# Moving the value projections and a pair's query tiles into the first steps of an attention loop

### What does this kernel compute?

```python
q = (x @ Wq + bq).reshape(B, T, Hh, d)
k = (x @ Wk + bk).reshape(B, T, Hh, d).transpose(0, 2, 1, 3)
v = (x @ Wv + bv).reshape(B, T, Hh, d).transpose(0, 2, 1, 3)
p = (pos_emb @ Wp + bp).reshape(pos_emb.shape[0], P, Hh, d).transpose(0, 2, 1, 3)
q_u = (q + pos_bias_u).transpose(0, 2, 1, 3)
q_v = (q + pos_bias_v).transpose(0, 2, 1, 3)
matrix_bd = jnp.matmul(q_v, p.transpose(0, 1, 3, 2))
matrix_bd = rel_shift(matrix_bd)[:, :, :, :T] * scale
scores = jnp.matmul(q_u, k.transpose(0, 1, 3, 2)) * scale + matrix_bd
attn = jax.nn.softmax(scores.astype(jnp.float32), axis=-1).astype(x.dtype)
out = jnp.matmul(attn, v)
...
return out @ Wo + bo
```

### Which lines change?

The value projection of a pair of sequences and one query tile move, on TensorE and on VectorE, from the list of early work to the steps 0 to 3 of the loop, one of each per step. The query tiles now take their banks in turn with the raw groups of the loop. The wait for the query tiles ahead of the first scores goes; the one ahead of group 32 stays.

```diff
--- before.py
+++ after.py
@@ -861,7 +861,6 @@
     LAST = QUARTERS - 1
     DVE_COPIES = N - s.B
     EW = s.TP
-    VALUES_AFTER = range(HALF - 1, FIRST - 4, 4)
     RESIDUAL_BESIDE = (N - 8,)
     ADDED_LATE = 2
     WHOLE = s.H - 2
@@ -1022,14 +1021,17 @@
             return range(min(FIRST + HALF * half + first, ALL_GROUPS), min(FIRST + HALF * half + end, ALL_GROUPS))
 
         early = [(RAW, q) for q in range(HALF)]
-        for i, kind in enumerate((KEYS, KEYS, QUERIES, QUERIES)):
-            early += [(kind, 2 * (i % 2) + j) for j in range(2)]
-            early += [(RAW, q) for q in range(HALF + 4 * i, HALF + 4 * (i + 1))]
+        for i in range(FIRST // s.CHUNK - CHUNKS):
+            if i < 2:
+                early += [(KEYS, 2 * i + j) for j in range(2)]
+            early += [(RAW, q) for q in range(HALF + s.CHUNK * i, HALF + s.CHUNK * (i + 1))]
         jobs = []
         for n in range(N):
             jobs += [(RAW, q) for q in raw_groups(n)]
             if key_tile(n) is not None:
                 jobs.append((KEYS, key_tile(n)))
+            if n < 4:
+                jobs.append((QUERIES, n))
 
         block = ctx.enter_context(nc.Block())
 
@@ -1174,6 +1176,8 @@
                         raw(beside[i])
                 if key_tile(n) is not None:
                     place_keys(key_tile(n))
+                if n < 4:
+                    place_queries(n)
 
             def project_values(p):
                 wait(pe, v_copied, 4 * p)
@@ -1240,15 +1244,14 @@
 
             for kind, number in early:
                 (place_queries, place_keys, raw)[kind](number)
-                if kind == RAW and number in VALUES_AFTER:
-                    project_values(VALUES_AFTER.index(number))
             wait_copied(pe, FIRST)
             pe.wait_ge(keys_copied, 4)
-            pe.wait_ge(queries_copied, 4)
             scores(0)
             for n in range(N + 4):
                 if n + 1 < N:
                     scores(n + 1)
+                if n < s.PAIRS:
+                    project_values(n)
                 if 2 <= n < N + 2:
                     turn_weights(n - 2)
                 if 4 <= n < N + 4:
@@ -1420,18 +1423,16 @@
             nc.vector.tensor_reduce(bias_rows[:, :], ident[:, BIAS_ROW:PARTS:STEP], AX_X, ALU.add).then_inc(ones_summed, 1)
             dve.wait_ge(ones_summed, 1)
             for kind, number in early:
-                if kind == QUERIES:
-                    copy_queries(number)
                 if kind == RAW and number % 3 == 1:
                     copy_raw(number)
-                if kind == RAW and number in VALUES_AFTER:
-                    copy_v(VALUES_AFTER.index(number))
             for n in range(N + 5):
                 if n < N:
                     add_positions(n)
                 if 1 <= n < N + 1:
                     invert(n - 1)
-
+                if n < s.PAIRS:
+                    copy_queries(n)
+                    copy_v(n)
                 if n - 5 in COPIED_AFTER:
                     copy_values(n - 5)
                 if 3 <= n < DVE_COPIES + 3:
```

### What did one profiled run look like?

The page is one execution under the profiler, slowest core; times in us unless marked ns, Lnnn a source line. Parts: engine busy times, 40 slices in busy tenths (PEclk is TensorE's granted clock), DMA queues, the critical chain, the costliest instruction groups (busy, mean ns, idle before and its releaser), DMA issues.

```text
span 301.8 us, 5604 instructions; the slowest of 8 cores (296.2 to 301.8 us)
## 1 busy us (share of the span) xinstructions
PE 271.3 (90%) x1762; PEld 200.3 (66%) x1762; DVE 216.8 (72%) x599; ACT 166.4 (55%) x476; POOL 106.2 (35%) x129
## 2 busy tenths in 40 slices
PE   2999999999999999659698899999899998999980
PEld 2777978888888888534475566666566665666750
DVE  3669699999974003396728469979786879989864
ACT  2262740033030002359554899898989897957762
POOL 8300000004000000331190478547855594655510
PEclk9999999999999999987969579999999999999996
DMA  7980845151000000000479999999999999994013
GB/s 162 264 301 10 244 173 211 60 209 46 3 1 1 2 0 0 1 0 2 139 197 260 255 321 310 298 317 327 265 282 329 325 282 308 291 261 130 1 48 91
DMA packets 40949, 50.75 MB, mean 168 GB/s; under 512 B 2904, under 2 KB 38584, under 8 KB 39992
## 3 DMA queue, kind: packets, MB, share of 16 engines
q1 hardware_dynamic: 40396, 50.14, 56.1%
q10 hardware_dynamic: 524, 0.25, 0.4%
HBM read 28.35 MB, written 18.86 MB: 156 GB/s over the span
## 4 chain that ended last, share of the span: by engine, by line
PE 24%; DMA 8%; DVE 6%; ACT 5%; POOL 4%; issue 3%; SPq 0%; DVEq 0%; ACTq 0%; POOLq 0%
DMA bd<-scratch_scores 8%; PE e_p L1197 7%; PE o_p L1215 6%; PE s_p L1168 5%; ACT e_sb L1286 3%; POOL e_sb L1114 2%; PE raw_p L1152 2%; POOL q_rows L1099 1%; PE o_p L1184 1%; ACT raw_sb L1272 1%; DVE x_neg L1354 1%; PE raw_p L1134 1%; DVE q_stack L1417 1%; DVE y L1367 1%; PE raw_p L1237 1%
## 5 line engine op out<-in xcount | busy, mean ns | idle before, releaser
L1114 POOL TENSOR_TENSOR e_sb<-e_sb,inverse 128x504 f32<-128x504 f32 x64 | 65.7, 1031 | 51.6 <-DVE inverse L1343 51.5
L348 PE MATMUL gram_p<-x_parts 128*128 128x512 f32 (+1 forms) x312 | 77.7, 357 | 0.0
L1286 ACT ACTIVATE e_sb<-x_neg,neg_max 128x252 f32<-128x252 f32 x128 | 63.8, 504 | 14.2 <-DVE neg_max L1354 12.7
L348 PEld LDWEIGHTS gram_p<-x_parts 128*128 128x128 f32 x312 | 58.4, 188 | 10.6 <-issue 1.3
L1354 DVE CUSTOM_DVE_ANT_0 x_neg<-s_p,bd 128x252 f32<-128x252 f32 x128 | 48.1, 414 | 11.8 <-DMA bd<-scratch_scores 6.8
L1197 PE MATMUL e_p<-ident,e_sb 128*128 128x128 f32 x256 | 42.5, 290 | 3.9 <-DVE e_t L995 2.3
L995 DVE COPY e_t<-e_p 128x512 f32<-128x512 f32 x56 | 38.2, 683 | 9.0 <-PE o_p L1215 7.0
L351 PE MATMUL gram_p<-x_parts 128*128 128x512 f32 x104 | 41.1, 395 | 0.0
L1215 PE MATMUL o_p<-e_t,v_sb 128*32 128x128 f32 x512 | 40.7, 281 | 0.2 <-ACT e_t L995 0.2
L1272 ACT ACTIVATE raw_sb<-raw_p 128x272 f32<-128x272 f32 x110 | 37.1, 391 | 6.9 <-PE raw_p L1134 6.9
L1197 PEld LDWEIGHTS e_p<-ident,e_sb 128*128 128x128 f32 x256 | 28.8, 144 | 14.6 <-issue 5.6
(11 more groups left out here) (177 smaller groups left out, 346.4 us busy)
## 6 DMA issues: line engine op xcount, KB each, us to landing
scratch_scores<-raw_sb SPq DMA_DIRECT2D x32, 544.0 KB, 6.9
bd<-scratch_scores SPq DMA_DIRECT2D x32, 504.0 KB, 8.1
x_raw<-in_x_chunks SPq DMA_DIRECT2D x4, 1536.0 KB, 8.5
q_stack<-parts SPq DMA_DIRECT2D x18, 128.0 KB, 5.9
x_raw<-in_x_chunks SPq DMA_DIRECT2D x2, 768.0 KB, 9.6
x_raw<-in_x_chunks SPq DMA_DIRECT2D x1, 1280.0 KB, 12.6
x_in<-in_x_own SPq DMA_DIRECT2D x4, 256.0 KB, 8.9
p_stack<-pos_parts SPq DMA_DIRECT2D x24, 32.0 KB, 1.8
```

The costliest lines, as they stand in the source:

```text
L348: nc.tensor.matmul(gram_p[bank][:, 0:2 * lags * s.D], high, data[:, t + lag:t + lag + lags, :, :].rearrange("p t a c -> p (t a c)"), start ...
L1114: nc.gpsimd.tensor_tensor(data, data, inverse[:, n % E_SLOTS, :].unsqueeze(2).to_broadcast([s.TT, 2, s.T]), ALU.mult).then_inc(normed, 1)
L1286: nc.scalar.activation(e_sb[:, n % E_SLOTS, a, 0:s.T], x_neg[:, n % 2, a, :], ACT.Exp, scale=-1.0, bias=neg_max[:, n % 2, a:a + 1], accum_ ...
```

### How long did it take before?

| | |
|---|---|
| median of 3 runs | 306.01 us |
| profiled execution, its own time | 303.61 us |
| its span, slowest core (core 1) | 301.8 us |
| TensorE, VectorE, ScalarE, GpSimd busy | 90%, 72%, 55%, 35% |
| 147.8 to 164.1 us (ahead of the loop): TensorE busy, granted clock, DMA share | 15.12 of 16.30 us, 0.79, 0.72 |
| 164.1 to 180 us (first steps): granted clock, DMA share | 0.68, 1.00 to 1.09 |
| 180 to 240 us: DMA share | 1.04 to 1.06 |
| copy of one query tile to `q_stack`, VectorE, 128x512 | 0.74 us |

### What was expected?

TensorE and the raw scores' round trip through the DMA queue were taken to set the pace in turn. Step 4 1.1 us later, less 0.7 us of load waits, gave 306.4 us, range 304.3 to 308.9.

### What happened to the run time?

New time over old: 1.035, so slower.

The changed kernel took 319.23 us (median of 4 runs, 314.77 to 320.02), against 306.06 us before (4 runs, 305.94 to 313.59): 1.035 times as long, 95% interval 1.020 to 1.050. In some executions a few cores run some per cent longer at a lower clock; ratios and intervals leave such executions out (here two of the four), so they aren't the quotients of the medians. It became slower, by far more than any term of the prediction; that it is over 2% is just short of shown by these runs, as the interval begins at 1.0198. The profile shown here is of an execution of 319.76 us (span 318.0 us, core 1): on that core TensorE's clock was also at 0.76 in 280 to 300 us, so the size of the loss is read from all cores, and only its place from core 1.

A forecast was written before the change was run, and what follows sets the result against it.

The forecast's parts named there:

- Where the change acts: Ahead of the loop: the shifted-score load, there at about 162.9 us, holds the first subtraction to about 163.3, some 1.3 earlier.
- TensorE fills the gap with the projection and tiles of the first steps (about 3 us): Before the first subtraction: TensorE does about 3 us of the first steps' moved work, then idles about 3 us more.
- a step is 2.56 us there: Loop steps 0 to 3: VectorE's work, with the moved copies, two overlapping subtractions and the inverse, makes 2.56 us per step.
- the predicted 174.2: Start of step 4: reached at about 174.2 us against 173.07 before, so 1.1 us later.
- the 10.9 of the sum: First subtraction (about 163.3 us) to step 4 (about 174.2): four steps, 10.2 us, plus one copy of weights, 0.69.
- The 0.7 us from an earlier DMA stream: Later loop: stores 3 to 5 and a load go about 3 us earlier, removing about 0.7 of 6.8 us load waits.
- The way named to the other side: Middle of the loop: the queue, not TensorE, sets the pace; filling its early idle time removes most later waits, 304.5 us.

### Why was the prediction wrong?

**Where the change acts: right.** The prediction had the load of the shifted scores hold the first subtraction at about 162.9 to 163.3 us, whatever was taken off TensorE ahead of it. On core 1 the load released it at 161.89 us (164.65 before), 1.4 us earlier than said, and in every kernel whose early work had shrunk by both parts the wait ahead of it was the load's, on 39 of 40 cores.

**The step that failed: "TensorE fills the gap with the projection and tiles of the first steps (about 3 us)".** It did not. TensorE idled about as long as predicted, but ahead of that work and not behind it: it stood 3.53 us at the key tile of step 1, ahead of the first value projection. The three banks (a bank holds what one matmul writes) for raw scores also hold the tiles and go round in turn, and this key tile's turn fell on the bank of query tile 0. That bank is given back by a copy that VectorE has behind its first subtraction, which waits for the load. The projection was ready to run and stood behind in TensorE's order.

**The step built on it: "a step is 2.56 us there", by the sum of VectorE's work.** From each subtraction to that of the next step it took 6.05, 4.6, 5.9 and 5.4 us on core 1. Each engine's order held the other: subtraction, copy of the query tile, tiles, value projection, copy of the values, next subtraction. VectorE waited 12.2 us for the four projections. Summing an engine's work gives the length of a step only if its inputs are ready, and the change had put those inputs behind that same engine's output. Step 4 started at 183.79 us on core 1, in place of the predicted 174.2 (173.07 before); the medians over the cores are 182.3 us and 171.7 before.

**The main cause, stated outright.** The loss is the closed ring between TensorE and VectorE in steps 0 to 3, in which each waits for what the other has behind its own wait: step 4 came 10.6 us later, and 9.0 us of this were still there at the last subtraction. It is shown by opening the ring and leaving all moved work in place. With the tiles placed behind the value projection the kernel took 305.5 us, and 313.3 us with them ahead, on one chip; the median span of all cores was 300.1 and 308.9 us, and 299.5 us in the kernel before. On another chip, with the projection issued ahead of the scores the kernel took 0.998 times the time of before (0.993 to 1.003), and with the copy of the values behind the next subtraction 1.003 times (0.998 to 1.007), where the changed kernel, measured beside the kernel before in runs of its own, took 1.035 times (1.020 to 1.050).

**That the open ring comes near the prediction is in part luck.** With the tiles behind the projection, step 4 came at 173.2 us (median of the cores), near the predicted 174.2, and that kernel's 305.5 us lies near the 306.4 predicted. But on core 1 its first subtraction started at 159.9 us and not at 163.3, and it took 13.0 us from there to step 4 and not the 10.9 of the sum: two misses that partly cancel. Work moved into the steps does cost something there: in the three kernels with the ring open step 4 came at 173.2 to 174.6 us, against 171.7 us in the kernel before. The order in which it waits was left out.

**The 0.7 us from an earlier DMA stream: not shown.** From 188 us on VectorE waited for loads 5.6 us on core 1 before and after, and 4.5 and 4.6 us on core 0; the mean of the eight cores was 3.6 us before, 3.1 us after and 4.0 us with the tiles behind the projection, with single cores from 0.2 to 5.9 us, so 0.7 us can't be told from the spread. The stream itself did not come earlier: the DMA share of 180 to 200 us fell from 1.04 to 0.64 on core 1.

**The way named to the other side** (most of the later waits for loads vanish, 304.5 us) did not come about: on core 1 these waits were 6.8 us before and 5.6 us after.

**The clock is a smaller part.** On core 1 the granted clock fell to 0.50 (1.2 GHz) by 150 us in both kernels, behind a TensorE that was all but idle at 146 to 148 us. In the kernel before it was back at 1.00 at 158 us, with TensorE busy throughout; in the changed kernel it stayed at 0.50 up to 166 us, with TensorE busy for 1.42 of 2 us at 156 to 158 us and for none at 160 to 162 us. The projection of step 0 took 1.85 us; one at the full clock took 1.15. But in the changed kernel core 5, with a clock of 0.87 over 164 to 180 us, still took 19.9 us from subtraction 0 to subtraction 4; core 3, with 0.55, took 22.5. The 2.6 us between the two go with the lower clock, and aren't the 10. And with the copy of the values behind the next subtraction, a core at a clock of 0.73 over the same stretch took 11.9 us from subtraction 0 to subtraction 4, where a core of the changed kernel at 0.71 took 21.8. The Trainium skill, "TensorE: Matmul & The Clock Gate", section "What's actually happening", states that the clock is set by how busy TensorE has been of late, 1.2 GHz in the idle state and 2.4 in the busy one. The trace agrees, with the lag that "of late" implies: at 152 to 156 us the clock of the changed kernel was still 0.50, with TensorE busy throughout.

That an engine with ready work behind a waiting instruction does nothing is what both engines show here: 3.53 us on TensorE and 3.81 us on VectorE in step 0. The Trainium skill, "PSUM — Partial Sum Buffer", section "Engine vs sequencer instructions", calls the queues of the other engines strict FIFO and says that matmuls start and complete in program order; the trace agrees.

**Left open.** With both parts moved and the ring open, the kernel is about as fast as before; whether the 305.5 us are a real gain over 308.2 (301.9 to 310.6) these runs don't tell; by the median span over all cores (300.1 against 299.5 us) there is none. How the loss splits between the four steps' waits was not tried one by one. With the values alone moved it took 1.005 times as long (0.9997 to 1.011), with a median span over all cores of 305.0 us against 302.6 us before; a cost of some 2 us of that half by itself is likely and not shown.

### What carries over to other kernels?

Before work is moved into another engine's loop, write down both engines' orders with the new items, give each buffer its turn in the ring, and follow the waits round once: if the way leads from a step back to the next step of the same engine through all of them, the step takes the sum, not the largest. Work whose inputs are there (here the first projection) goes ahead of work that waits for a buffer. And a buffer shared in turn ties together whatever uses it: its next user waits until whatever stood there has been copied, and not only for its own input.

### What did the hardware show that was not expected?

With the copy of the values behind the next subtraction, TensorE of one core stood for 6.3 us at one wait, beside a VectorE that waited 7.0 us for its load, and the core was no later for it: its span was 301.2 us, those of the other cores 299.3 to 306.3 us with waits of 0.4 to 2.5 us. Waits of 3.5, 1.9, 1.6 and 1.6 us in the changed kernel went with 9 us of loss. The kernel before also differs from chip to chip and from run to run more than its first three runs (305.94 to 306.12 us) said: its medians beside the experiments were 308.16 us (304.59 to 317.91, 31 runs) and 308.18 us (301.91 to 310.58, 7 runs), on two chips on which the median span over all cores was 302.6 and 299.5 us. With eight cores, of which the slowest sets the time, the median over the cores shows a mechanism better than the time of a few runs.
